# One 512-column product for both parts of the probabilities in the context mixing of seven head pairs

## The edit

In pairs 5, 6, 10, 11, 12, 13 and 14 `mix_context_wide` replaces `mix_context`. The HI part of the context is multiplied with both parts of the probabilities in one matmul of 512 columns, which fills a PSUM bank: the columns of the HI probabilities in its first half and those of the LO probabilities in its second. The LO part of the context adds its 256-column product to the first half. Each half `j` so takes a whole bank; one is the bank of `cmix`, the other is the first bank of the transposed probabilities (`pT_ps[:, 0:2]`). ScalarE copies the second half of each bank to `cm_full`, VectorE adds the first half to that in place, after `sums(n+1)` in its order, and the transposes of pair n+1, which write into the borrowed bank, wait for VectorE's last sum. The first wide matmul waits for the LO part of the first half of the probabilities, where before it waited for the HI part alone.

```diff
--- before.py
+++ after.py
@@ -133,6 +133,16 @@
     return 2 * sum(KEY_PAIRS[:l])
 
 
+def mixed_wide(n):
+
+    return through_dram(n) and layer_of(n)[1] < PAIRS - 2
+
+
+def wide_through(n):
+
+    return sum(mixed_wide(m) for m in range(1, n + 1))
+
+
 def gs_through(n):
 
     return sum(not has_keys(m) for m in range(n + 1))
@@ -191,6 +201,7 @@
         bcast_ps, out_ps = pT_ps[:, 0], columns(pT_ps[:, 2:4])[:, 0:D]
         last_pT = (pT_ps[:, 0], scores_ps[:, 1, 0:2 * QN].rearrange("p (h q) -> p h q", h=2), qT_bank, pT_ps[:, 2])
         last_cmix = (cmix_ps[:, 0], g_ps[:, 0])
+        wide_cmix = (pT_ps[:, 0:2], cmix_ps[:])
         lnT_ps = (x_ps[:, 0], pT_ps[:, 0, 0])
         key_ps = (scores_ps[:, 0], scores_ps[:, 1], columns(g_ps[:]), q_bank[:], columns(cmix_ps[:]), x_bank[:], columns(pT_ps[:, 2:4]))
         vo_ps = columns(cmix_ps[:]).rearrange("p (c d) -> p c d", d=D)
@@ -284,6 +295,7 @@
         chain, cT_lo, first_keys_lo, q_rows_ready, q_lo, g_lo, k_lo, lb_ready, shift_ready, probs_ready, rz_ready, weight_rows_ready, first_probsT_back, t_lo, last_c_copied, mix_full, x_lo, x_added, stage_bias_used = (
             sem(s) for s in ("dve_chain", "cT_lo", "first_keys_lo", "q_rows_ready", "q_lo", "g_lo", "k_lo", "lb_ready", "shift_ready", "probs_ready", "rz_ready", "weight_rows_ready",
                              "first_probsT_back", "t_lo", "last_c_copied", "mix_full", "x_lo", "x_added", "stage_bias_used"))
+        lo_sums_copied = sem("lo_sums_copied")
         x_centred, down_hi, down_lo, gelu_hi, gelu_lo = (sem(s) for s in ("x_centred", "down_hi", "down_lo", "gelu_hi", "gelu_lo"))
         warm_ready, var_ready, xn_ready, h_hi, h_full_ready, h_lo, result_ready = (
             sem(s) for s in ("warm_ready", "var_ready", "xn_ready", "h_hi", "h_full_ready", "h_lo", "result_ready"))
@@ -647,6 +659,13 @@
                     act.wait_ge(x_done, n - 2)
                 act.wait_ge(c_done, n)
                 nc.scalar.activation(cm_full[:, n % 2], cmix_ps[:], ACT.Copy).then_inc(c_copied, 1)
+
+            def lo_sums_copy(n):
+                if n > 2:
+                    act.wait_ge(x_done, n - 2)
+                act.wait_ge(c_done, n)
+                for j in range(DC):
+                    nc.scalar.activation(cm_full[:, n % 2, j], wide_cmix[j][:, 1], ACT.Copy).then_inc(lo_sums_copied, 1)
 
             def last_cmix_copy():
 
@@ -759,7 +778,7 @@
                     if l + 1 < LAYERS and a == PAIRS - 1:
                         split_hi(n + AHEAD[0], 0)
                     if a < PAIRS and n < LAST - 1:
-                        cmix_copy(n)
+                        lo_sums_copy(n) if mixed_wide(n) else cmix_copy(n)
                 if l + 1 < LAYERS:
                     split_hi(n0 + PAIRS - 1 + AHEAD[1], 1)
                 if l + 1 < LAYERS:
@@ -866,6 +885,12 @@
                 dve.wait_ge(t_hi, 2 * n + j - 1)
                 chunks = slice(2 * j, 2 * j + 2)
                 nc.vector.tensor_tensor(probsT[:, LO, chunks], pT_ps[:, chunks], probsT[:, HI, chunks].bitcast(F32), ALU.subtract).then_inc(t_lo, 1)
+
+            def add_lo_sums(n):
+                for j in range(DC):
+                    dve.wait_ge(lo_sums_copied, 2 * wide_through(n) - 1 + j)
+                    ins = nc.vector.tensor_tensor(cm_full[:, n % 2, j], wide_cmix[j][:, 0], cm_full[:, n % 2, j], ALU.add)
+                ins.then_inc(c_copied, 1)
 
             def last_cmix_copy():
                 dve.wait_ge(c_done, LAST + 1)
@@ -1036,6 +1061,8 @@
                         g_parts_lo(n + 2)
                     if a + 1 < PAIRS:
                         sums(n + 1, (lambda: query_rows(n + 3)) if a == 0 else None)
+                    if a < PAIRS and mixed_wide(n):
+                        add_lo_sums(n)
                     if a == PAIRS - 2 and l + 1 < LAYERS:
                         add_out(n - 1)
                     if l + 1 < LAYERS and a == PAIRS - 1:
@@ -1187,6 +1214,8 @@
                 else:
                     pe.wait_ge(t_lo, 2 * n - 2)
                     pe.wait_ge(v_add_done, max(m for m in range(n) if not through_dram(m)))
+                    if mixed_wide(n - 1):
+                        pe.wait_ge(c_copied, n - 1)
                 for c in range(TC):
                     if c == TC // 2:
                         pe.wait_ge(x_added, n - 1 if layer_of(n)[1] else n)
@@ -1235,6 +1264,18 @@
                             for s in context_parts:
                                 ins = nc.tensor.matmul(cmix_ps[:, j], cS[:, s, c, j * P:(j + 1) * P], probsT[:, part, c],
                                                        start=(c == 0 and (part, s) == (HI, LO)), stop=(c == TC - 1 and part == LO))
+                ins.then_inc(c_done, 1)
+
+            def mix_context_wide(n):
+
+                pe.wait_ge(c_copied, n - 1)
+                for j in range(DC):
+                    for c in range(TC):
+                        if j == 0 and c % 2 == 0:
+                            pe.wait_ge(t_lo, 2 * n - 1 + c // 2)
+                        at = slice(j * P, (j + 1) * P)
+                        nc.tensor.matmul(wide_cmix[j], cS[:, HI, c, at], probsT[:, :, c], start=(c == 0), stop=False)
+                        ins = nc.tensor.matmul(wide_cmix[j][:, 0], cS[:, LO, c, at], probsT[:, HI, c], start=False, stop=(c == TC - 1))
                 ins.then_inc(c_done, 1)
 
             def last_mix():
@@ -1391,7 +1432,9 @@
                         queries(n + 3)
                     if a + 2 < PAIRS and not has_keys(n + 2):
                         q_times_k(n + 2)
-                    if n < LAST and a < PAIRS:
+                    if a < PAIRS and mixed_wide(n):
+                        mix_context_wide(n)
+                    elif n < LAST and a < PAIRS:
                         mix_context(n, lambda: (query_transposes(n + 2) if a == 0 else None, None if through_dram(n) else spread_transposes(n)))
                         if a == 0:
                             queries(n + 3)
```

## The program it belongs to

```python
def _cross_attention(q_in, kv_in, wq, bq, wk, bk, wv, bv, wo, bo, bias_k, bias_v):
    qh = (q_in @ wq + bq).reshape(b, q_len, H, K)          # H = 16, K = 128
    kh = (kv_in @ wk + bk).reshape(b, t, H, K)             # t = 512
    vh = (kv_in @ wv + bv).reshape(b, t, H, K)
    kh = concatenate([kh, bias_k]); vh = concatenate([vh, bias_v])   # one more key and value
    weights = softmax(einsum('bqhk,bthk->bhqt', qh, kh) / sqrt(K))
    ctx = einsum('bhqt,bthk->bqhk', weights, vh).reshape(b, q_len, H * K)
    return ctx @ wo + bo

x = x0 + alpha * single_head_attention(x0, ctx)            # stage 0, no bias rows
x = x + _cross_attention(layer_norm(x), ctx, ...)          # layer 1: pairs 1 to 8 of the kernel
x = x + _cross_attention(layer_norm(x), ctx, ...)          # layer 2: pairs 9 to 16
x = x + gelu(layer_norm(x) @ w_fc1 + b_fc1) @ w_fc2 + b_fc2
```

## Where the time went without the edit

| | |
|---|---|
| time, median of 3 runs | 205.17 us (204.82 to 205.73) |
| the profiled execution's own time | 205.3 us |
| its span, slowest core (all cores) | 203.7 us (202.4 to 203.7) |
| granted TensorE clock | 1.000 of full on that core |
| TensorE matmuls busy | 196.0 us, 96% of the span |
| TensorE weight loads busy | 174.8 us, 86% |
| VectorE busy | 136.6 us, 67% |
| ScalarE busy | 124.7 us, 61% |
| GpSimd busy | 87.2 us, 43% |
| context mixing (L1236), 360 matmuls of 256 columns | 48.2 us busy |
| ScalarE's share of the chain that ended last | 0% |
| TensorE's, and VectorE's | 81%, 2% |

### Profiler output for the unedited kernel

The page is one execution under the profiler, slowest core; times in us unless marked ns, Lnnn a source line. Parts: engine busy times, 40 slices in busy tenths (PEclk is TensorE's granted clock), DMA queues, the critical chain, the costliest instruction groups (busy, mean ns, idle before and its releaser), DMA issues.

```text
span 203.7 us, 5217 instructions; the slowest of 8 cores (202.4 to 203.7 us)
## 1 busy us (share of the span) xinstructions
PE 196.0 (96%) x1319; PEld 174.8 (86%) x1319; DVE 136.6 (67%) x356; ACT 124.7 (61%) x292; POOL 87.2 (43%) x130
## 2 busy tenths in 40 slices
PE   7889989999999999999999999999999999999894
PEld 6658658999999999989998778899898989899683
DVE  0056877889876767576635789889787676854361
ACT  2256746587676765769763655777782929668051
POOL 1107595647653274445881412363731313434300
PEclk9999999999999999999999999999999999999999
DMA  4999598047880877652550027148566525050000
GB/s 82 288 309 312 118 267 320 3 71 290 238 234 5 231 76 211 125 162 30 207 206 0 15 55 181 67 42 224 116 244 118 171 104 130 3 129 0 3 2 26
DMA packets 12980, 27.57 MB, mean 135 GB/s; under 512 B 1656, under 2 KB 7688, under 8 KB 12952
## 3 DMA queue, kind: packets, MB, share of 16 engines
q1 hardware_dynamic: 12952, 27.24, 49.5%
HBM read 27.08 MB, written 0.16 MB: 134 GB/s over the span
## 4 chain that ended last, share of the span: by engine, by line
PE 81%; DMA 11%; issue 3%; DVE 2%; SPq 1%; POOL 1%; ACT 0%; DVEq 0%; ACTq 0%; POOLq 0%
PE cmix_ps L1236 21%; PE scores_ps L1068 18%; PE x_bank L1074 7%; PE pT_ps L1198 7%; PE q_bank L1068 6%; PE pT_ps L1068 6%; DMA key_shift_rows<-key_shift 4%; DMA pair_rows_sb<-key_shift_rows 4%; PE g_ps L1074 3%; DMA key_rows_sb<-key_rows 3%; PE g_ps L1068 2%; PE q_bank L1103 2%; PE x_bank L1068 1%; PE cmix_ps L1250 1%; PE scores_ps L1295 1%
## 5 line engine op out<-in xcount | busy, mean ns | idle before, releaser
L1236 PE MATMUL cmix_ps<-probsT,c_parts 128*128 128x256 f32 x360 | 48.2, 287 | 0.1
L1236 PEld LDWEIGHTS cmix_ps<-probsT,c_parts 128*128 128x128 f32 x360 | 44.6, 191 | 0.4 <-issue 0.3
L445 POOL TENSOR_TENSOR w_kq_parts<-raw_kq,w_kq_parts 128x256 fp32r<-128x256 f32 x42 | 30.8, 762 | 18.3 <-ACT w_kq_parts L558 11.6
L445 POOL TENSOR_TENSOR w_o_parts<-raw_vo,w_o_parts 128x256 fp32r<-128x256 f32 x32 | 23.2, 746 | 35.8 <-ACT w_o_parts L558 35.8
L606 ACT ACTIVATE probs<-scores_ps,softmax_stats 128x512 f32<-128x512 f32 x33 | 22.7, 690 | 8.5 <-DVE softmax_stats L834 6.1
L868 DVE TENSOR_TENSOR probsT<-pT_ps,probsT 128x512 fp32r<-128x512 f32 x30 | 19.3, 685 | 9.7 <-ACT probsT L627 9.3
L825 DVE TENSOR_REDUCE softmax_stats<-scores_ps 128x1 f32<-128x512 f32 x33 | 22.5, 681 | 2.7 <-PE scores_ps L1068 2.5
L467 POOL TENSOR_TENSOR bias_products<-q_rows,pair_rows_sb 128x256 f32<-128x256 f32 x16 | 12.7, 796 | 18.7 <-DVE q_rows L800 17.1
L627 ACT ACTIVATE probsT<-pT_ps 128x512 fp32r<-128x512 f32 x30 | 16.4, 595 | 6.8 <-PE pT_ps L1198 6.5
L1068 PE MATMUL scores_ps<-cT_parts,gS 128*128 128x512 f32 x84 | 20.4, 391 | 0.0
L1068 PEld LDWEIGHTS scores_ps<-cT_parts,gS 128*128 128x128 f32 x84 | 15.3, 189 | 2.9
(11 more groups left out here) (198 smaller groups left out, 371.8 us busy)
## 6 DMA issues: line engine op xcount, KB each, us to landing
raw_vo<-weights SPq DMA_DIRECT2D x19, 512.0 KB, 6.8
raw_kq<-weights SPq DMA_DIRECT2D x18, 512.0 KB, 8.1
pair_rows_sb<-query_rows SPq DMA_DIRECT2D x16, 128.0 KB, 4.4
pair_rows_sb<-key_shift_rows SPq DMA_DIRECT2D x16, 128.0 KB, 5.4
weight_spread<-bias_weight_rows SPq DMA_DIRECT2D x9, 128.0 KB, 5.1
raw_kq<-first_weights SPq DMA_DIRECT2D x2, 256.0 KB, 4.5
cT_raw<-cT SPq DMA_DIRECT2D x1, 512.0 KB, 6.9
c_raw<-c_rows SPq DMA_DIRECT2D x1, 512.0 KB, 8.4
```

Source lines behind the costliest of these rows:

```text
L445: ins = nc.gpsimd.tensor_tensor(wS[half][:, n % SLOTS[half], LO, to], raw[half][:, n % RAW_SLOTS[half], at], wS[half][:, n % SLOTS[half], ...
L1236: ins = nc.tensor.matmul(cmix_ps[:, j], cS[:, s, c, j * P:(j + 1) * P], probsT[:, part, c], start=(c == 0 and (part, s) == (HI, LO)), stop ...
```

## Measured

New time over old: 1.0071, so slower.

The changed kernel took 207.33 us (median of 10 runs) against 205.88 us for the kernel before in the same stretch; the ratio is 1.0071, with a 95% interval of 1.0049 to 1.0092, so about 1.5 us slower. On a part of the executions, of both kernels, one or both dies ran at a lower clock and the time was 212 to 222 us; the two medians include them, the ratios and all other times here leave them out.

What follows compares the result with a forecast made beforehand. TensorE was taken to bound the kernel; 0.4 + 0.7 + 0.4 + 0.2 us lost behind pairs 10, 11, 14 and 6, less 0.4 us gained in pairs 5, 12 and 13, gave 1.3 us slower: 206.5 us, range 204.7 to 208.2.

Steps and rivals of the forecast that it cites:

- What bounds the kernel: Where the change acts, TensorE was said to bound the kernel, its groups following almost without gaps at full clock.
- Gain of fewer matmuls: In the mixing of the seven changed pairs, 8 of 24 matmuls fewer: 0.14 us a pair, 1.0 us in all.
- Cost of a sum: On VectorE, two 128x256 additions a pair were to cost about 0.38 us each, 0.8 us a pair.
- Loss behind pair 10: The next transposes were to wait 0.6 us for the additions ending at 139.95, of which 0.4 us is loss.
- Loss behind pair 11: Transposes said to wait for VectorE already; the additions were to move their end from 148.65 to about 149.3, 0.7 us.
- Losses behind pairs 6 and 14: Hardly a wait after pair 14, but later maxima and softmax on VectorE: 0.4 us there, 0.2 us in pair 6.
- Pairs 5, 12 and 13 covered: Twelve score matmuls of 2.91 us between mixing and transposes were to cover the additions, leaving a 0.14 us gain each.
- ScalarE's second copy off the path: The added copy on ScalarE was to cost nothing, being off the path.
- The way to the other side: Weight loads hidden, mixing 0.4 us a pair shorter, VectorE's idle time swallowing additions: 203.3 us; faster by over 0.5%: 0.10.

## Review

### Why the prediction was right in its sum and wrong in several terms

The forecast was 206.5 us from 205.17 us, 1.3 us slower; measured was a ratio of 1.0071, about 1.5 us. That the sum came out so near is in part luck. By the starts of TensorE's groups on core 1, the terms behind pairs 10 and 11, forecast at 1.1 us, measured 1.32; those of pairs 6 and 14, forecast at 0.6, measured 0.10; the gain in pairs 5, 12 and 13, forecast at 0.4, measured 0.26; and 0.36 us came from a place that the forecast did not have.

The main cause of the loss: VectorE's two sums of 0.4 us each stand in its queue right behind the scaling of the probabilities, and TensorE's next transposes wait for them. With the sums left out (and with them the products with the LO probabilities), and the wide matmuls kept, the kernel took 203.99 us, 0.9967 of the kernel before (0.9951 to 0.9983). With the old mixing put back in pairs 10 and 11 alone the ratio was 1.0011 (0.9995 to 1.0027). So most of the loss is made behind these two pairs, 1.32 us by the starts of TensorE's groups, where only six score matmuls separate the mixing from the next transposes, and the sums make it.

Point by point:

- **What bounds the kernel.** The forecast said TensorE, almost without gaps. Right: a wait of 0.57 us in TensorE's timeline ahead of the transposes of pair 11 went with a turn longer by 0.68 us.
- **Gain of fewer matmuls.** Forecast 0.14 us a pair, 1.0 us over seven. With the sums left out, seven pairs gained 0.50 us: the term was twice too large. The mixing shrank from 2.95 to 2.86 us in pairs 5, 12 and 13, from 2.95 to 2.90 in pairs 6 and 14, and from 2.87 to 2.83 in pairs 10 and 11. Setting the wide matmuls back to halves of 256 columns cost 0.10 us behind each of pairs 12 and 13. The step that failed: the price was read from two groups of equal matmuls, 229 ns for 512 columns (twelve score matmuls in 2.75 us, from 155.81 to 158.56 in the changed kernel) and 123 ns for 256 columns (24 in 2.95 us). The wide mixing alternates the two, and one of each took 358 ns (8 times in 2.86 us), not 352; and in pairs 10 and 11 a matmul of 256 columns took only 120 ns before. Why pairs 6 and 14 gained only 0.05 us is open. The Trainium skill (TensorE: Matmul & The Clock Gate, Back-to-back issue gap) gives an isolated matmul of N columns at the full clock N/2.4 + 2.5 ns, by which, as an estimate, 8 fewer would give 0.02 us a pair. In this trace a matmul of 512 columns took 229 ns, which is 16 ns above its columns' time of 213 ns at 2.4 GHz and not 2.5, and the measurement decides.
- **Cost of a sum.** Forecast 0.38 us each, 0.8 for both; they took 0.38 and 0.41, overlapped a little, and were done in 0.72. Right.
- **Loss behind pair 10.** Forecast 0.4 us; measured 0.68 on every core. The step that failed: the transposes were set to start when the sum ends. They start 0.25 us after (140.32 to 140.57), and that is all of the difference: the sums start 0.08 us later in the turn than the addition that they displace did, take 0.08 us less than forecast, and so end where the forecast had them.
- **Loss behind pair 11.** Forecast 0.7 us, measured 0.64. The size was right for a wrong reason. The forecast had the transposes of pair 12 already wait for VectorE in the kernel before, as 8 of them took 1.45 us instead of 1.04, and moved their end by the sums. That is so only on two of the eight cores, 0 and 4, and the rows that it was read from were of core 4: there the scaling of the probabilities took 1.38 us instead of 0.88. On the other cores the transposes of pair 12 took 1.04 us, there was no wait before, and the loss is that of pair 10 over again. In the changed kernel the scaling took 0.88 us on all cores, and on cores 0 and 4 the next turn got 0.41 us back that it got on no other core (T12-T13, the time from the transposes of pair 12 to those of pair 13, fell from 10.36 to 9.88 us there, and from 9.94 to 9.87 on the others).
- **Losses behind pairs 6 and 14.** Forecast 0.2 and 0.4 us, measured nearly nothing (start to start, before and after: transposes of pair 6 to 7 9.00 and 9.01 us, 7 to 8 8.29 and 8.33, 14 to 15 9.00 and 9.01, 15 to 16 5.78 and 5.82). The step that failed: of the 0.8 us that the sums take on VectorE, 0.2 us behind pair 6 and 0.4 behind pair 14 were taken to reach TensorE by way of the maxima and the softmax that follow. VectorE's timeline of core 1 has the addition into `x` start at 174.32 and the LO parts of the probabilities at 176.68 before, 2.36 us; after, the first sum starts at 175.78 and the LO parts at 178.26, 2.48 us. The idle time there, 0.24 us of it a wait for the scores, took up all but 0.12 us.
- **Pairs 5, 12 and 13 covered.** Right for 12 and 13: the spacings of the transposes behind them shrank by 0.07 and 0.09 us. It is right for pair 5 too: 9.93 us became 9.83.
- **The stretch between the layer norm and pair 9.** Not forecast at all: 0.36 us, a quarter of the loss. VectorE's last instruction of the layer norm starts that much later, on all cores, in the kernels with the sums and in none without them; why is open. It fills most of the hole that pairs 6 and 14 left in the sum.
- **ScalarE's second copy off the path.** Right: the sums follow the scaling on VectorE without idle time, so they did not wait for the copy, and no idle time of TensorE is put down to it.
- **The way to the other side.** The forecast held a time of 203.3 us possible, with 0.4 us a pair gained and the sums swallowed by idle time. Neither came. (Seven times 0.4 us from 205.17 gives 202.4 us, so its figure doesn't follow from its terms.)

The borrowed bank is not the whole of it. With the wait for it taken away and VectorE kept busy for 0.7 us in the same place, 0.41 us was still lost in the one undisturbed turn, since the addition into `x`, behind the sums, gates the second half of the transposes. With the busy time moved behind that addition, the one core that had no collision lost nothing in that turn, and the turn before was 0.34 to 0.45 us shorter on all eight cores. So two things hang on the place of the sums, the free bank and the addition into `x`, and freeing the bank alone would have given back less than half of the 0.7 us, by that one turn.

### What to carry to other kernels

A change that takes up to 0.1 us from TensorE and gives 0.7 us to VectorE has to be priced by the place of the new work in the order of VectorE: list what waits for instructions behind it, take the shortest stretch of TensorE work that covers it, and add the time from the end of the one engine's work to the start of the other's, here 0.25 us. Where one core has an odd duration in a repeated group (1.45 us beside 1.04), look at the other cores before it carries a sum. A stand-in for a cost must have the same kinds of operands as the real one: two additions out of SBUF alone took up to 1.67 us where two with an input from PSUM took 0.72.

### What the runs showed of the hardware

**Who starts first decides whether VectorE or GpSimd is held up.** In the kernel with the sums left out and two maxima behind the addition into `x`, the scaling of the probabilities, two instructions from SBUF to SBUF, on core 4, VectorE and then GpSimd:

```profile
146.78 1.38 DVE L873 TENSOR_SCALAR probs<-probs,softmax_stats 128x512 f32<-128x512 f32 x2
```

```profile
147.14 1.60 POOL L458 TENSOR_TENSOR w_kq_parts<-raw_kq,w_kq_parts 128x256 fp32r<-128x256 f32 x2 [0.50 <-ACT w_kq_parts L571]
```

And on core 1, VectorE and then GpSimd:

```profile
146.28 0.88 DVE L873 TENSOR_SCALAR probs<-probs,softmax_stats 128x512 f32<-128x512 f32 x2
```

```profile
146.70 1.74 POOL L458 TENSOR_TENSOR w_kq_parts<-raw_kq,w_kq_parts 128x256 fp32r<-128x256 f32 x2 [0.55 <-ACT w_kq_parts L571]
```

By their spacing of 0.40 us the second scaling was due at 147.18 on core 4, just after GpSimd had begun at 147.14, and at 146.68 on core 1, just before GpSimd began. The one case cost VectorE 0.5 us (1.38 against 0.88), the other GpSimd 0.14 us (1.74 against 1.60). The Trainium skill (SBUF — State Buffer, SBUF: two separate sides) says that the two engines share a port pair as an exclusive lock: on one side stands a VectorE instruction in a 2-port perf mode, or one with two SBUF inputs (only against a GpSimd instruction that reads SBUF), on the other the GpSimd instruction, and whichever starts first has the pair for the whole instruction. The order of starts on the two cores agrees, and so do the additions with two SBUF inputs, 0.71 us a pair alone and 1.67 us beside GpSimd; in which mode the scaling ran, the trace does not show. The sums of the changed kernel, one input from PSUM, took 0.38 and 0.41 us at 139.60 while GpSimd worked from 139.10 to 140.80, so they were not touched.

**A late start on VectorE that moves with the program.** The timeline of VectorE, core 4, of the changed kernel, last instruction of the layer norm between the layers:

```profile
112.51 0.41 DVE L945 TENSOR_SCALAR q_rows<-x_bank,vecs_sb 128x128 f32<-128x128 f32 x1
113.44 0.42 DVE L948 TENSOR_TENSOR hT_parts<-q_rows,hT_parts 128x256 fp32r<-128x256 f32 x1 [0.53 <-DVE q_rows L945]
```

Before, VectorE stood idle for 0.17 us ahead of the same instruction, here for 0.53 us, and this on all eight cores (from the transposes of the layer norm to those of pair 9, core 1: 12.39 and 12.75 us). The longer gap was there in every kernel with the sums (12.75 us, 12.76 with the old mixing in pairs 10 and 11, 12.89 with narrow halves) and in none without them (12.38 to 12.41), all on core 1. In the kernels with two other instructions in place of the sums a gap of the same size stood elsewhere, behind the reciprocal of pair 11 (core 4, two maxima in place):

```profile
136.50 0.17 DVE L868 RECIPROCAL softmax_stats<-softmax_stats 128x2 f32<-128x2 f32 x1
137.13 0.16 DVE L871 TENSOR_TENSOR weight_columns<-softmax_stats 128x2 f32<-128x2 f32 x1 [0.46 <-DVE softmax_stats L868]
```

In the next turn of the same kernel the two are 0.27 us apart, not 0.63. The trace names nothing that ended these gaps. ScalarE was not late: its part of `hT_parts`, which the instruction of the layer norm also waits for, was done 0.17 us ahead of that instruction in the kernel before, and 0.52 us ahead of it in the changed one (core 1). That it comes with where an instruction falls in VectorE's program is only a guess; it was not tried, and the cause of these 0.36 us stays open.
